# Attention scores in a tower kernel: computed a second time with keys on partitions, in place of turned on TensorE

## The diff under test

The scores are computed twice. The first time is as before, with queries on partitions, and serves the row maximum alone: the sums go to a buffer that nobody reads. The maximum is split in three bf16 parts by four chained GpSimd instructions, transposed, and written by a DMA as three more contraction rows (99 in place of 96) beside the stacked queries, against rows of -1 beside the stacked keys. The second time, two products of 256 columns a head give scores with keys on partitions and the maximum taken off; the bias is added there by eight products of 32 output partitions each, which read a strip of the shifted bias in three bf16 parts. The turns, ScalarE's centering and the product for the maximum go. The stacked operands have four buffers in place of two.

Heads 0 to 3 of a sequence are now turned in its step and heads 4 to 7 in the next. The orders within a step are new on every engine: GpSimd splits the maximum first and issues the indirect DMAs last, VectorE normalizes sequence n+3 first. Weights, the bias window and w1 come laid out and transposed as inputs, so the setup's transposes, its shifted bias products and one w1 transpose and copy a step go.

```diff
+PARTS = 3
+KMAX = KROWS + PARTS
...
+                    columns = bass.ds(b.n * 2 * P, 2 * P)
+                    sp.dma_start(w1T[:, columns], w1_t[:, columns]).then_inc(S["w1_in"], 16)
+                b = at(0)
+                if b.live:
+                    sp.wait_ge(S["maxT_done"], b.n + 1)
+                    sp.dma_start(stack[b.quarter][KROWS:KMAX, 0, :, :], maxT[b.par][:, :]).then_inc(
+                        max_stacked[b.par], 16)
...
         @block.gpsimd, a step in its new order:
+                b = at(0)
+                    g.wait_ge(S["scored_dve"], NT * H * b.n + NT * H)
+                    m, rest, parts = row_max[b.par], max_rest[b.par], max_parts[b.par]
+                    g.tensor_copy(parts[:, :, 0, :], m[:, :, :]).then_inc(S["max_split"], 1)
+                    g.wait_ge(S["max_split"], SPLIT * b.n + 1)
+                    g.tensor_tensor(rest[:, :, :], m[:, :, :], parts[:, :, 0, :], ALU.subtract).then_inc(
+                        S["max_split"], 1)
+                    g.wait_ge(S["max_split"], SPLIT * b.n + 2)
+                    g.tensor_copy(parts[:, :, 1, :], rest[:, :, :]).then_inc(S["max_split"], 1)
+                    g.wait_ge(S["max_split"], SPLIT * b.n + 3)
+                    g.tensor_tensor(parts[:, :, 2, :], rest[:, :, :], parts[:, :, 1, :], ALU.subtract).then_inc(
+                        S["max_split"], 1)
+                b = at(-2)
+                    g.wait_ge(S["ln2_dve"], LN2 * b.n + LN2)
...
+                b = at(3)
+                    g.wait_ge(S["part2_done"], b.n + 1)
...
                 b = at(4)
                     g.wait_ge(S["stat_dve"], STAT * b.n + STAT)
...
                     g.tensor_tensor(rstd[b.par][:, :], var_eps[b.par][:, :], minus_half[:, :], ALU.pow).then_inc(
                         S["rstd_pool"], 1)
+                b = at(-3)
+                    g.wait_ge(S["slot_dve"], SLOT * b.n + SLOT)
...
+                    scatter(b, 0)
+                    scatter(b, 1)
...
         @block.scalar
-                def center(b, h):
-                    if b.live:
-                        act.wait_ge(S["minus_max_done"], b.n + 1)
-                        for t in range(NT):
-                            part = scored[:, b.par, h, t * T:(t + 1) * T]
-                            ins = act.activation(part, part, ACT.Identity,
-                                                 bias=minus_max[b.par][:, t, h - CENTERED_FROM:h - CENTERED_FROM + 1])
...
         @block.vector, in its new order (statistics of at(4) after score(5, 0)):
+                b = at(3)
+                    v.wait_ge(S["rstd_pool"], 2 * b.n + 2)
...
+                score(4, 1)
+                b = at(4)
                     for t in range(NT):
                         v.bn_stats(stats[b.par][:, t, :], tile_of(b, t)).then_inc(S["stat_dve"], 1)
+                score(5, 0)
                     for t in range(NT):
                         v.bn_aggr(moments[b.par][:, t, :], stats[b.par][:, t, :]).then_inc(S["stat_dve"], 1)
+                score(5, 1)
...
         @block.tensor, turn(b, h):
-                    if h >= CENTERED_FROM:
-                        pe.wait_ge(S["centered"], CENTERED * b.n + h - CENTERED_FROM + 1)
+                    if h == 0:
+                        pe.wait_ge(max_stacked[b.par], 16 * b.half + 16)
+                    st = stack[b.quarter]
                     bank = ps_turn[h % 2]
                     for j in range(NT):
-                        for t in range(NT):
-                            mm = pe.matmul(bank[:, j * T + t * P:j * T + (t + 1) * P],
-                                           scored[:, b.par, h, t * T + j * P:t * T + (j + 1) * P], ident[:, :],
-                                           start=(j + t == 0), stop=(h >= CENTERED_FROM and j + t == 2 * NT - 2),
-                                           is_transpose=True, skip_group_check=True)
...
+                        pe.matmul(bank[:, j * T:(j + 1) * T], st[0:KMAX, 1, h, j * P:(j + 1) * P],
+                                  st[0:KMAX, 0, h, :], start=(j == 0), stop=False, skip_group_check=True)
+                    for c in range(STRIPS):
+                        j, q = divmod(c * STRIP, P)
+                        at_u = FARTHEST - STRIP * c
+                        mm = pe.matmul(bank[q:q + STRIP, j * T:(j + 1) * T], strip_sel[:, :],
+                                       strips[:, h, at_u:at_u + T], start=False, stop=(j == NT - 1),
+                                       skip_group_check=True)
                     mm.then_inc(S["turned_mm"], 1)
...
         @block.tensor, a step in its new order (the comments name what stands there):
                 score(0)
+                turn(at(-1), 4)
+                    pe.wait_ge(S["max_split"], SPLIT * b.n + SPLIT)
+                        mm = pe.transpose(max_ps[:, t * P:(t + 1) * P],
+                                          max_parts[b.par][:, t, :, :].rearrange("p a h -> p (a h)"), identb[:, :])
                 score(1)
+                turn(at(-1), 5)
+                values(at(-1), 0)
...              # embedding of at(4), xn of at(3) turned, ranks of at(-3)
                 score(2)
+                turn(at(-1), 6)
...              # queries and keys of at(3)
+                score(3)
+                turn(at(-1), 7)
+                score(4)
+                    pe.wait_ge(S["xn2_done"], NT * b.n + NT)
...              # xn2 of at(-2) turned
+                turn(at(0), 0)
                 values(at(-1), 1)
+                score(5)
...              # logits
+                turn(at(0), 1)
...              # v of at(3)
+                score(6)
                 turn(at(0), 2)
...              # output of at(-1) turned
+                score(7)
                 turn(at(0), 3)
```

More of the change, by code:

```diff
@@ L290, in tower_kernel @@
         stacked = [sem(f"stacked{i}") for i in range(2)]
-        STAT, LN2, RSTD2, ROUTE, COUNT, SLOT = 4, 4, 2, 8, 2, 4
+        max_stacked = [sem(f"max_stacked{i}") for i in range(2)]
+        STAT, LN2, RSTD2, ROUTE, COUNT, SLOT, SPLIT = 4, 4, 2, 8, 2, 4, 4
         SP, PE, DVE = mybir.EngineType.SP, mybir.EngineType.PE, mybir.EngineType.DVE
@@ L639, in _, with load_strips @@
         def _(sp):
[L640 to L652, removed]
+            sp.dma_start(embT[:, :], emb_t).then_inc(S["table_in"], 16)
+            sp.dma_start(convT[:, :, :], conv_t).then_inc(S["table_in"], 16)
+            def load_strips():
+                sp.wait_ge(S["bias_split"], PARTS + 1)
+                sp.dma_start(bias_rows[:, :, :], bias_part[:, :, :]).then_inc(S["bias_out"], 16)
+                sp.wait_ge(S["bias_out"], 16)
+                for part in range(PARTS):
+                    shifted = bass.AP(bias_rows, part * BIAS_EXT, [[1, STRIP], [PARTS * BIAS_EXT, H], [1, STRIPW]])
+                    sp.dma_start(strips[part * STRIP:(part + 1) * STRIP, :, :], shifted).then_inc(S["strips_in"], 16)
             def step(at):
-                if written_out(at(0), BIAS_STEP - 1):
-                    shift_bias()
+                if written_out(at(0), -4):
+                    load_strips()
                 b = at(6)
@@ L861, in step @@
                         S["part1_done"], 1)
+                exp(at(-1), 6)
+                exp(at(-1), 7)
+                b = at(3)
+                if b.live:
+                    act.wait_ge(S["rest_done"], b.n + 1)
+                    act.copy(qk_part[b.par][:, :, 1, :], qk_rest[b.par][:, :, :]).then_inc(S["part2_done"], 1)
                 b = at(-2)
@@ L983, in step @@
                 if written_out(at(1), 0):
-                    v.wait_ge(S["bias_done"], 6)
-                score(0, 0)
-                place(v, at(-3), 0)
-                score(0, 1)
-                place(v, at(-3), 1)
+                    v.wait_ge(S["bias_win_in"], 16)
+                b = at(3)
+                if b.live:
+                    v.wait_ge(S["rstd_pool"], 2 * b.n + 2)
+                    for t in range(NT):
+                        v.tensor_scalar(xn[b.par][:, t, :], tile_of(b, t), moments[b.par][:, t, 0:1],
+                                        rstd[b.par][:, t:t + 1], ALU.subtract, ALU.mult).then_inc(S["xn_done"], 1)
@@ new lines, in step @@
+                score(1, 0)
+                if b.live:
+                    v.wait_ge(S["o_norm_done"], b.n + 1)
+                    h = hres[:, bass.ds(NT * b.n, NT), :]
+                    v.tensor_tensor(h, h, o_norm[:, :, :], ALU.add).then_inc(S["hres_done"], 1)
+                score(1, 1)
+                if b.live:
+                    v.wait_ge(S["hres_done"], b.n + 1)
+                    settled(v, S["vector_passed"], b)
+                    for t in range(NT):
+                        v.bn_stats(stats2[:, t, :], tile_of(b, t)).then_inc(S["ln2_dve"], 1)
@@ new lines, in step @@
+                score(2, 0)
+                if b.live:
+                    v.wait_ge(S["ln2_dve"], LN2 * b.n + NT)
+                    settled(v, S["vector_passed"], b)
```

(109 more changed lines are left out.)

441 lines of the change are left out of this document (149 added, 292 removed).

## The computation

```python
h = relu(conv(emb_table[x]))                                  # (32, 256, 128)
q, k, v = (layernorm(h) @ W.T for W in (Wq, Wk, Wv))          # 8 heads of 16
scores = einsum('bhid,bhjd->bhij', q, k) * 16 ** -0.5 + rel_pos_bias[:, clip(i - j)]
h = h + einsum('bhij,bhjd->bhid', softmax(scores), v)
logits = layernorm(h) @ gate_weight.T                         # top 2 of 16 experts
h = h + sum_k gate_k * y_mean[expert_k]    # y_mean[e] = mean over the tokens of e of silu(x @ w1[e].T), times w2[e].T
```

## The kernel as it stood

| what | value |
| --- | --- |
| time, median of 3 runs | 717.46 us (716.33 to 718.56) |
| span of the profiled execution | 717.1 us |
| stretch 115 to 515 us: busy PE / DVE / ACT / POOL | 345.5 / 310.0 / 289.1 / 211.4 of 400 us |
| DVE, bias and row maximum (L975), whole span | 202.8 us, 512 times |
| PE, turns (L1153) and subtraction of the maximum (L1161) | 157.8 and 49.3 us |
| ACT, centering (L824) | 115.4 us, 256 times |
| POOL, issue of the indirect DMAs (L749) | 127.6 us, 128 times |
| granted TensorE clock in four stretches of 100 us from 115 us | 0.98, 0.95, 0.98, 1.00 of full speed |
| start of the same product (L1314) in two steps that follow each other | 300.00 and 314.69 us |

### Profiler output for the unedited kernel

One profiled execution on the slowest core, in us unless ns is written; L12 is line 12 of the kernel. 1 busy time (PEld: TensorE's weight loads), 2 busy tenths in 40 slices (PEclk: granted clock), 3 DMA queues, 4 the chain that ended last, 5 costly groups with the idle time before them and its releaser, 6 DMA issues.

```text
span 717.1 us, 18308 instructions
## 1 busy us (share of the span) xinstructions
PE 606.2 (85%) x4522; PEld 403.7 (56%) x4523; DVE 526.4 (73%) x2379; ACT 469.8 (66%) x1107; POOL 296.0 (41%) x508
## 2 busy tenths in 40 slices
PE   3879988888887888888778888899629999999947
PEld 2647766565675666667556666666414444444423
DVE  4367887877886886887688887888485777777775
ACT  1338877766775866677676777678816777777700
POOL 4222355554554545455455555555647730000000
PEclk9989999999998999999999999999958999999979
DMA  2443343232433233233223333231036642222108
GB/s 56 144 110 87 77 104 100 77 95 66 100 95 84 79 83 94 74 94 98 72 76 92 92 92 84 66 82 45 30 102 167 164 113 67 68 67 69 33 1 234
DMA packets 109138, 63.37 MB, mean 88 GB/s; under 512 B 14326, under 2 KB 105987, under 8 KB 109083
## 3 DMA queue, kind: packets, MB, share of 16 engines
q1 hardware_dynamic: 100594, 49.61, 27.0%
q0 software_dynamic: 6176, 12.66, 6.0%
q10 hardware_dynamic: 2313, 0.53, 0.4%
HBM read 23.87 MB, written 13.71 MB: 52 GB/s over the span
## 4 chain that ended last, share of the span: by engine, by line
PE 47%; DVE 21%; issue 15%; POOL 10%; DMA 2%; ACT 2%; DVEq 1%; ACTq 1%; SPq 0%; POOLq 0%
PE ps_score L598 9%; PE ps_turn L598 9%; POOL expert_rows L749 5%; DVE scored L975 5%; PE ps_turn L1153 5%; PE ps_score L1139 5%; PE ps_val L1176 4%; PE bank_b L1245 4%; POOL rstd L760 3%; PE bank_a L1201 2%; DVE xn L1043 2%; DVE largest_at L345 1%; DVE row_max L975 1%; DMA bias_t<-in_L_attn_rel_pos_bias 1%; DVE o_norm L1059 1%
## 5 line engine op out<-in xcount | busy, mean ns | idle before, releaser
L975 DVE CUSTOM_DVE_ANT_0 scored<-ps_score,arena 128x256 f32<-128x256 f32 x512 | 202.8, 414 | 39.2 <-PE ps_score L1139 21.0
L832 ACT ACTIVATE probs<-ps_turn 128x512 f32<-128x512 f32 x256 | 152.5, 601 | 94.7 <-PE ps_turn L1153 76.1
L749 POOL DMA_INDIRECT expert_rows<-xn,slot_i x128 | 127.6, 997 | 100.6 <-DVE slot_i L397 69.6
L1153 PE MATMUL ps_turn<-ident,scored 128*128 128x128 f32 x1024 | 157.8, 277 | 0.7 <-ACT probs L832 0.6
L1139 PE MATMUL ps_score<-arena 96*128 96x256 bf16 x512 | 101.3, 280 | 46.4 <-DVE row_max L975 40.7
L533 DVE TENSOR_TENSOR scored<-scored,probs 128x512 f32 x144 | 99.7, 692 | 44.8 <-ACT probs L450 44.6
L1153 PEld LDWEIGHTS ps_turn<-ident,scored 128*128 128x128 f32 x1024 | 121.1, 143 | 7.9 <-ACT probs L832 1.4
L824 ACT ACTIVATE scored<-scored,minus_max 128x256 f32<-128x256 f32 x256 | 115.4, 504 | 0.0
L1139 PEld LDWEIGHTS ps_score<-arena 96*128 96x128 bf16 x512 | 38.5, 99 | 80.2 <-DVE row_max L975 58.6
L598 PE MATMUL ps_score<-w1T,probs 128*128 x144 | 73.8, 608 | 0.2 <-issue 0.2
L598 PE MATMUL ps_turn<-w1T,probs 128*128 x144 | 72.6, 600 | 0.0
(11 more groups left out here) (219 smaller groups left out, 996.3 us busy)
## 6 DMA issues: line engine op xcount, KB each, us to landing
arena<-qk_part SPq DMA_DIRECT2D x384, 64.0 KB
probs<-expert_rows SPq DMA_DIRECT2D x72, 64.0 KB, 1.8
xnT<-expert_rows SPq DMA_DIRECT2D x72, 64.0 KB, 1.8
tok<-in_x SPq DMA_DIRECT2D x32, 128.0 KB
w_in<-in_L_ffn_w SPq DMA_DIRECT2D x32, 128.0 KB, 3.5
arena<-in_L_ffn_w POOLq DMA_DIRECT2D x64, 64.0 KB, 2.2
out<-hres SPq DMA_DIRECT2D x16, 256.0 KB, 2.7
expert_rows<-xn,slot_i POOLq DMA_INDIRECT x128
```

Of the source, the lines that this page charges most:

```text
L749: g.indirect_dma_start(expert_rows[0:ZERO_ROW, :], bass.IndirectOffsetOnAxis(slot_i[b.par][:, c:c + 1], 0), xn2[b.par][:, t, :], None).the ...
L832: act.activation(probs[:, h, :], ps_turn[h % 2][:, :], ACT.Exp).then_inc(S["exp_done"], 1)
L975: v.tensor_tensor_reduce(scored[:, b.par, h, t * T:(t + 1) * T], ps_score[h % 2][:, t * T:(t + 1) * T], bias[:, h, u:u + T], 1.0, LOW, ALU ...
L1153: mm = pe.matmul(bank[:, j * T + t * P:j * T + (t + 1) * P], scored[:, b.par, h, t * T + j * P:t * T + (j + 1) * P], ident[:, :], start=(j ...
```

## A guess before measuring

A loop through TensorE, VectorE and GpSimd was to set a 16.5 us step: 1.8 us more in about 26 steps, +47 us, less 13 us of setup, about +34 us. Predicted 750 us, range 700 to 788; chance of slower 0.70.

## Timing with the edit

Slower: a run takes 21.5% more time than it did.

The kernel after takes 871.83 us (median of 4 runs, 870.02 to 872.81) beside 717.25 us before (median of 4): a ratio of 1.2146, with an interval of 1.2124 to 1.2168. That is 154.6 us more. The profiled executions span 869.7 and 717.1 us.

A forecast was written before the change was run, and what follows sets the result against it.

The forecast's parts named there:

- The loop: Per step, maximum's transposes through head 5, statistics, GpSimd's indirect DMAs and split to the next maximum: 15.9 to 17.5 us, taken as 16.5.
- GpSimd's terms: GpSimd's part of that circuit: rstd and copy 1.3 us, four indirect DMAs 5.1, four split instructions 1.2.
- TensorE's part of the loop: TensorE from the maximum's transposes to head 5: 7.5 us, more where it also waits for the second normalization.
- The number of steps: Steps in the pipeline that get longer: about 26, each by 1.8 us, together +47 us.
- The setup: Before the pipeline: the 9.8 us bias load and the shifted products go, 13 us less for both.
- TensorE's own work: TensorE's work in a pipeline step: about 0.5 us shorter.
- A new turn: TensorE's new turn of a head in the pipeline: about 0.5 us, where the old took 0.44, with 0.21 more for four heads.
- The strips: Eight products of 32 output partitions in each new turn on TensorE: should overlap four at a time.

## Looking back

### Why the prediction was wrong, with the right side and the wrong size

**The main cause.** The change made the kernel 154.6 us slower (871.83 against 717.25 us) because it put two of TensorE's blocks where their inputs come late: the transposes of the row maximum near the start of a step, behind a split that GpSimd does only after four indirect DMAs, and the transposes of the second normalization ahead of head 0, behind queries and keys. In 24 of the 31 steps TensorE waits 4.0 and 1.6 us there, and behind the 4.0 us it runs at half clock for 4 to 5 us; such a step takes 20.5 us, against 14.7 in most steps of before. With these two blocks moved later in TensorE's order and nothing else changed but the copies and routing steps that follow them, the kernel took 760.7 us: 111 of the 154 us were back. In its trace the 1.6 us are gone, the 4.0 us are down to 1.3 to 2.0, and the steps at full clock take 14.9 to 15.3 us.

**The loop was right.** The prediction found, from the order of the blocks, a loop from the maximum's transposes over head 5, the statistics, rstd, four indirect DMAs and the split back to the next maximum. The trace after has it: transposes at 302.69 us, head 5 at 314.20, statistics at GpSimd 315.58, DMAs from 316.95, next transposes at 323.17. GpSimd's terms, 1.3, 5.1 and 1.2 us, were forecast at 7.6 us together and measured 7.6 (315.58 to 323.17).

**The term that failed is TensorE's part of the loop.** From the maximum's transposes to the product of head 5 it was put at 7.5 us, with up to 1.6 us more for the second normalization. To the end of that product it took 11.9 us: 2.0 us because TensorE comes out of the wait at half clock (the same instructions took 5.9 us there and 3.9 at full clock, when filler products kept the engine busy through the wait), 1.6 us for the wait on the second normalization, and about 0.8 us of work undercounted. The prediction took in the second of these only in part, with 16.5 us for the step between 15.9 without it and 17.5 with it; the clock had no term in it at all, though the trace before already shows a step of 17.65 us at a clock of 0.90 between steps of 14.7 at 1.00. A loop that makes an engine idle and slows the clock behind the idle stretch is longer by that too. The Trainium skill, page "TensorE: Matmul & The Clock Gate", section "HAM oscillation — how this bites in real kernels", describes matmul bursts that alternate with waits and run at the lower clock each time; this case's trace agrees, with a granted clock of 0.83 in each of five steps that follow each other.

**The number of steps was nearly right.** The extra time was taken as 1.8 us in about 26 steps. Between the first and the last maximum the kernel lost 146 us. Of these, 126 lie in 24 steps that take 20.5 us each and took 15.2 before (some of them were longer than 14.7), so 5.3 us a step: it is the size that failed. The other 20 us lie in the first four and the last three steps, for which the prediction had no term.

**The setup gave nothing back.** Forecast: 13 us less. The first maximum was transposed at 52.6 us, 2.5 us later than before. The slow load and the bias products did go, but new work took their place. In the chain of waits of the kernel after (start, length, what):

```profile
11.12 1.76 DVE stack_mem L907
...
17.54 1.76 DVE stack_mem L907
19.96 1.45 PE bank_a L1134 x12
```

Four memsets of the rows of -1, of three partitions and 2048 elements each, hold VectorE until 19.3 us, and the first embedding starts at 19.96 us where it started at 14.78 before.

**TensorE's own work was nearly right, and no cause.** The step's TensorE work was forecast 0.5 us shorter and is unchanged: 12.8 to 13.0 us busy at full clock, once both blocks are moved, against 12.7 to 12.9 before. A new turn was put at 0.5 us and takes 0.64 to 0.68 from its start to the next instruction (307.92 to 308.60 and 309.79 to 310.43 us in the trace after). The strips (the eight products of 32 output partitions that add the bias) do overlap: eight in 0.33 us, as counted in the chain of waits. With them left out the kernel took 870.5 us, with waits of 5.5 and 2.0 us in place of 4.0 and 1.6.

**The rivals that fell.** That GpSimd's order alone is to blame: with only the split moved ahead of the indirect DMAs the kernel took 843.1 us, 29 us less. That one of TensorE's two places is enough: with the second normalization alone moved it took 864.0 us, with the maximum alone 826.3. The gains do not add up, 8 and 46 alone and 111 together, since the wait that is left can bring the half clock by itself: with the maximum alone moved, a wait of 1.7 us was followed by some 13 us at half clock. With the split alone moved, waits of 1.3 and 1.7 us were left and steps ran at clocks of 0.75 to 0.90. With the split ahead and the second normalization later it took 760.3 us, so the first wait can be shortened at the split or at the maximum's place, and the result is the same. TensorE's order is one of two repairs for that wait; no run leaves the block for the second normalization in place and gets below 826 us.

**What stays open.** With both blocks moved the kernel is still some 43 us over the kernel before. Leaving out the strips as well takes 11 us off (749.8 us), which bounds their own work only roughly, since the clock was lower too. With the strips in, it takes 35 us more than before from the first to the last maximum (15.7 us a step against 14.6). Of these, 17 lie in the first four steps, two of which take 21 us; in each of the two TensorE waits for the DMA that writes the maximum's rows (5.7 and 2.0 us) and works at a clock of 0.61 and 0.67. Later steps lose to the clock as well: 16 of all 31 have a granted clock of 0.90 or less, and the 24 in the middle keep TensorE busy for 13.8 us on average, where those of before have 13.1. Another 8 us lie between the last maximum and the first product of the experts (44.7 against 36.5 us). No run separates the causes of these. Open too is what decides whether the clock falls behind a short wait: behind waits of 1.4 and 2.0 us in the same kernel it stayed at 1.00 once and fell to 0.50 once.

### What to carry to other kernels

Where engines work through fixed orders, write down each loop that closes over one step, with every engine's terms, before pricing what a change saves in work; work saved off the loop is worth nothing (64 products a sequence left out moved the time by 1.4 of 872 us). Then ask in which stretch the engine will idle, and price what follows at the lower clock, from rows of the kernel that already show such a step. When two waits can each cost the clock, taking away one can show little, so move both before dropping the idea.

### What the runs showed of the hardware that was not expected

- One wait well under the 4.0 us of the kernel after can be followed by the lower clock, and for long: with the maximum alone moved, a wait of 1.67 us was followed by some 13 us at 0.50 in which TensorE was busy throughout. Yet steps of the kernel before with a wait of 1.7 us kept a granted clock of 1.00. In the kernel with both blocks moved, the clock stayed at 1.00 behind a wait of 1.4 us, and behind one of 2.0 us it fell to 0.50 only after 2 us of work.
- Filler products that keep TensorE busy are not free of this: in a step where they started at half clock the 22 took 5.5 us in place of the 3.5 they were sized for.
- Eight products of 256 columns and 32 output partitions take 0.33 us in the chain of waits at full clock, where two of the same width and 128 output partitions take 0.22.
- A VectorE memset of 3 partitions by 2048 bf16 elements took 1.76 us.
